# Layer-1 attention: one loop over 16 head pairs of two batches, with the projections as 64-column fillers

**Trace summary.** One profiled execution on the slowest core, in us unless ns is written; L12 is line 12 of the kernel. 1 busy time (PEld: TensorE's weight loads), 2 busy tenths in 40 slices (PEclk: granted clock), 3 DMA queues, 4 the chain that ended last, 5 costly groups with the idle time before them and its releaser, 6 DMA issues.

```text
span 4579.2 us, 69489 instructions; the slowest of 8 cores (4540.6 to 4579.2 us)
## 1 busy us (share of the span) xinstructions
PE 4150.7 (91%) x25856; PEld 1968.7 (43%) x25856; DVE 2327.1 (51%) x3228; ACT 2138.3 (47%) x2683; POOL 226.6 (5%) x425
## 2 busy tenths in 40 slices
...
GB/s 159 142 154 135 143 158 125 174 154 154 157 143 105 132 155 157 124 106 24 6 28 33 25 43 131 33 1 24 33 28 29 136 47 47 47 41 40 47 47 37
DMA packets 161555, 401.09 MB, mean 88 GB/s; under 512 B 20295, under 2 KB 36807, under 8 KB 160713
## 3 DMA queue, kind: packets, MB, share of 16 engines
...
## 4 chain that ended last, share of the span: by engine, by line
PE 84%; DVE 4%; DVEq 4%; DMA 3%; issue 2%; another core or an unknown queue 1%; ACT 1%; ACTq 0%; SPq 0%
PE ps L1534 10%; PE ps L1564 10%; PE ps L902 10%; PE ps L860 9%; PE ps L1230 8%; PE ps L455 7%; PE ps L1217 7%; PE ps L1234 5%; PE ps L1293 3%; PE ps L1189 3%; PE ps L1178 2%; PE ps L895 2%; PE ps L1260 2%; DVEq L700 1%
## 5 line engine op out<-in xcount | busy, mean ns | idle before, releaser
L1321 ACT ACTIVATE Pr<-ps,shc 128x1024 bf16<-128x1024 f32 x1024 | 1108.9, 1117 | 159.5 <-PE ps L1217 111.4
L1580 ACT ACTIVATE h<-z 128x512 bf16<-128x512 f32 x256 | 161.2, 630 | 702.4 <-DVE z L1603 702.3
L860 PE MATMUL ps<-xnB,w1f 128*128 128x512 bf16 x2048 | 459.3, 382 | 23.1 <-DMA w1f<-s_w1t 14.1
L1534 PE MATMUL ps<-u,q 128*128 128x512 fp8e4 x2048 | 466.9, 382 | 10.4 <-DVE z L1603 5.5
L1230 PE MATMUL ps<-Pr,vk 128*64 128x512 bf16 x2048 | 418.8, 405 | 63.5 <-DVEq L1401 63.5
L902 PE MATMUL ps<-w2f,hT 128*128 128x512 fp8e4 x2048 | 447.2, 379 | 0.0
L1564 PE MATMUL ps<-u,q 128*128 128x512 fp8e4 x2048 | 447.2, 379 | 0.0
L938 ACT ACTIVATE hT<-ps,b1c 128x512 bf16<-128x512 f32 x256 | 175.1, 687 | 563.2 <-PE ps L860 559.2
L1217 PE MATMUL ps<-qT,kT 64*128 64x512 bf16 x2048 | 402.0, 388 | 11.4 <-ACT Pr L1321 2.3
L1234 PE MATMUL ps<-Pr,onesb 128*64 128x512 bf16 x2048 | 395.8, 382 | 0.0
L860 PEld LDWEIGHTS ps<-xnB,w1f 128*128 128x128 fp8e4 x2048 | 198.4, 98 | 258.9 <-issue 36.4
...
## 6 DMA issues: line engine op xcount, KB each, us to landing
wna<-L_ffn_W POOLq DMA_DIRECT2D x128, 512.0 KB, 4.3
wnb<-L_ffn_W POOLq DMA_DIRECT2D x128, 512.0 KB, 6.3
...
```

The lines of the kernel that those rows point to most:

```text
L860: mm = t.matmul(o, K.w1f[:, ft * D + j * P:ft * D + (j + 1) * P], xb[:, :, j, :], start=j == 0, stop=j == 7)
L1321: a.activation(K.Pr[i % NP][:], bank(K, 2 * (i % 2), 2), AF.Exp, bias=K.shc[:], scale=0.125).then_inc(S.a_ex, 1)
L1534: mm = t.matmul(bank(K, n % 2).rearrange("p (a b) -> p a b", a=4), K.q1[it % 3][:, j * P:(j + 1) * P], w1[:, 4 * fc:4 * fc + 4, j, :], sta ...
```

**Old kernel.**

| what | value |
| --- | --- |
| median of the runs | 4569.54 us |
| profiled execution: its own time | 4580.29 us |
| its span, slowest core (core 1) | 4579.2 us |
| TensorE busy | 4150.7 us (91%) |
| VectorE busy | 2327.1 us (51%) |
| ScalarE busy | 2138.3 us (47%) |
| chain that ended last: TensorE | 84% |
| chain: L1230, L1217, L1234 | 8%, 7%, 5% |
| TensorE before L1230, on VectorE's copy of the sums | 63.5 us |
| VectorE per V tile: L1346 (two of), L1350, L1352 | 691, 1225, 1220 ns each |
| phase 3: first work to the loads of phase 4 | 1916.6 to 3594.3 us of the span |

**Task.**

```python
q, k, v = (proj(Wq), proj(Wk), proj(Wv))
scores = jnp.einsum('bhqd,bhkd->bhqk', q, k) * SCALE
attn = jax.nn.softmax(scores, axis=-1)
out = jnp.einsum('bhqk,bhkd->bhqd', attn, v)
dot = jnp.sum(out * v, axis=-1, keepdims=True)
v_norm_sq = jnp.sum(v * v, axis=-1, keepdims=True) + EPS
out = out - xsa_scale * (dot / v_norm_sq) * v
out = out.transpose(0, 2, 1, 3).reshape(B, S, D_MODEL)
return jnp.einsum('bsd,ed->bse', out, Wo)
```

**Modification.** Phase 3 is called once. A unit is one head pair of one batch, 64 iterations long; 16 units make one loop of 1024 iterations. Ahead of it stand only the first half of V of batch 0 and K and Q of unit 0 (24 groups); K and Q of the next unit, V in halves, the transposes of the normed V (U), the sums for the correction (D) and the output projection (W) are all fillers in the loop, planned in `p3_plan` by chunk: 0 to 8 groups of 8 pieces in a chunk of 16 iterations. Sixteen W groups stay behind the loop. Every piece is two matmuls of 64 columns, one for each half of the columns, into PSUM banks 6 and 7 in turn. VectorE takes all groups out of PSUM (ScalarE took K and the first Q before); it copies both sums in one operation. The W groups have four load buffers in place of two; the exponentials' outputs six in place of eight.

```diff
-    for bi in (0, 1):
-        phase3(K, bi)
-        end_phase(K)
+    phase3(K)
+    end_phase(K)
...
-NP = 8
+NP = 6
+NU = 16
+NS = NU * 64
+NXH = 4
+def p3_plan(K):
+    K.wins = []
+    for m in range(64):
+        K.wins.append([])
+    for u in range(NU):
+        b, p = divmod(u, 8)
+        g = [("U", u, 0), ("U", u, 1)]
+        if p in (2, 3, 6, 7) and u < 14:
+            half = (u + 2) // 4
+            g += [("V", half, 8 * (p % 2) + t) for t in range(8)]
+        if u < 15:
+            g += [(c, u + 1, k) for k in range(4) for c in "KQ"]
+        if u in (8, 9):
+            g += [("W", 0, 16 * (u - 8) + t) for t in range(16)]
+        sizes = {2: (2, 0, 0, 0), 10: (3, 3, 3, 1), 18: (5, 5, 6, 2), 26: (7, 7, 7, 5)}[len(g)]
+        for c in range(4):
+            K.wins[4 * u + c], g = g[:sizes[c]], g[sizes[c]:]
+    K.wins[62] = [("W", 1, t) for t in range(8)]
+    K.wins[63] = [("W", 1, t) for t in range(8, 16)]
+    K.pro = [("V", 0, t) for t in range(16)] + [(c, 0, k) for k in range(4) for c in "KQ"]
+    K.F = {}
+    for g in K.pro:
+        K.F[g] = len(K.F)
+    for m in range(64):
+        if m >= 1:
+            K.F[("D", m - 1, 0)] = len(K.F)
+        for g in K.wins[m]:
+            K.F[g] = len(K.F)
+    K.F[("D", 63, 0)] = len(K.F)
+    K.tail = [("W", 1, t) for t in range(16, 32)]
+    for g in K.tail:
+        K.F[g] = len(K.F)
+def p3_pieces(K, i):
+    if i < 5:
+        return []
+    m, r = divmod(i - 5, 16)
+    if m > 63:
+        return []
+    if r == 0:
+        return [(("D", m - 1, 0), 0)] if m >= 1 else []
+    g = K.wins[m]
+    n = 8 * len(g)
+    span = 8 if m % 4 == 3 and len(g) <= 2 else 15
+    lo, hi = n * min(r - 1, span) // span, n * min(r, span) // span
+    return [(g[k // 8], k % 8) for k in range(lo, hi)]
...
+def p3_pe(K):
+    pe, S, t = K.pe, K.S, K.nc.tensor
...
+    for g in K.pro:
+        for j in range(8):
+            p3_pe_piece(K, g, j)
+    for i in range(NS + 6):
+        if i < NS:
+            u, qc, kt = i // 64, i // 16 % 4, i % 16
+            if i % 64 == 0:
+                pe.wait_ge(S.v_fe, K.F[("Q", u, 3)] + 1)
+            if i >= 2:
+                pe.wait_ge(S.a_ex, i - 1)
+            b0 = 2 * (i % 2)
+            for par in (0, 1):
+                rows = slice(par * 64, par * 64 + 64)
+                mm = t.matmul(bank(K, b0 + par), K.kT[u % 2][rows, kt * P:(kt + 1) * P],
+                              K.qT[u % 2][rows, qc * 512:(qc + 1) * 512], start=True, stop=True)
+            mm.then_inc(S.p_qk, 1)
+        if LAG <= i < NS + LAG:
+            p3_pe_av(K, i - LAG)
+        for g, j in p3_pieces(K, i):
+            p3_pe_piece(K, g, j)
+    p3_pe_piece(K, ("D", 63, 0), 0)
+    for g in K.tail:
+        for j in range(8):
+            p3_pe_piece(K, g, j)
+def p3_pe_av(K, i):
...
+    if kt == 0:
+        pe.wait_ge(S.v_od, i // 16)
+        pe.wait_ge(S.v_fe, K.F[("V", u // 4, 15)] + 1)
...
+def p3_pe_piece(K, g, j):
+    pe, S, t = K.pe, K.S, K.nc.tensor
+    kind, u, n = g
+    f = K.F[g]
+    bk = 6 + f % 2
+    if j == 0:
+        pe.wait_ge(S.v_fe, f - 1)
+    o = bank(K, bk)
+    last = j == 7
+    for par in (0, 1):
+        hs = slice(par * 64, par * 64 + 64)
+        if kind in "KQ":
+            xb = p3_xk(K, u // 8, 4 * n)
+            pe.wait_ge((S.wk_ld if kind == "K" else S.wq_ld)[u % 2], 16 * (u // 2 + 1))
+            w = (K.wk if kind == "K" else K.wq)[u % 2]
+            mm = t.matmul(o[hs].rearrange("p (a b) -> p a b", a=4),
+                          w[:, j * P + par * 64:j * P + par * 64 + 64], xb[:, :, j, :],
+                          start=j == 0, stop=j == 7, skip_group_check=True)
+        elif kind == "V":
+            xb = p3_xk(K, u // 2, n)
+            pe.wait_ge(S.wv_ld, 16 * (u + 1))
+            wv = K.wvT.ap().rearrange("p (i j r) -> p i j r", i=4, j=8)
+            mm = t.matmul(o[hs].rearrange("p (a b) -> p a b", a=4),
+                          xb[:, n % 4, j, hs], wv[:, :, j, :],
+                          start=j == 0, stop=j == 7, skip_group_check=True)
+        elif kind == "U":
+            pe.wait_ge(S.v_ut, 2 * u + n + 1)
+            c = (8 * n + j) * P
+            mm = t.transpose(t16(K, bk, BF16)[hs, j * P:(j + 1) * P],
+                             K.utok[:, c + par * 64:c + par * 64 + 64], K.ident[:])
+        elif kind == "W":
+            tt, hf = n // 2, n % 2
+            pe.wait_ge(S.wo1_ld, 16)
+            pe.wait_ge(S.v_at, 32 if u == 0 else 61 + n // 8)
+            w = K.woT.ap().rearrange("p (i j r) -> p i j r", i=8, j=8)
+            c = ((8 * u + j) % 10) * 2048 + tt * P + par * 64
+            mm = t.matmul(o[hs].rearrange("p (a b) -> p a b", a=4),
+                          K.at[:, c:c + 64], w[:, 4 * hf:4 * hf + 4, j, :],
+                          start=j == 0, stop=j == 7, skip_group_check=True)
+        else:
+            pe.wait_ge(S.v_pr, u + 1)
+            last = True
+            mm = t.matmul(o[hs], K.blk[:, hs], K.prod[:], start=True, stop=True,
+                          skip_group_check=True)
+    if last:
+        mm.then_inc(S.p_f, 1)
+def p3_se(K):
+    se, S, a = K.se, K.S, K.nc.scalar
+    p3_se_norm(K, 0)
+    for i in range(NS):
+        se.wait_ge(S.p_qk, i + 1)
+        if i >= NP:
+            se.wait_ge(S.p_av, i - NP + 1)
+        a.activation(K.Pr[i % NP][:], bank(K, 2 * (i % 2), 2), AF.Exp,
+                     bias=-14.0, scale=0.125).then_inc(S.a_ex, 1)
+        if i % 256 == 64 * 3 + 46 and i < 768:
+            p3_se_norm(K, i // 256 + 1)
+def p3_ve(K):
+    ve, S, v = K.ve, K.S, K.nc.vector
...
+    for g in K.pro:
+        p3_ve_take(K, g)
+        if g == ("V", 0, 15):
+            for hf in (0, 1):
+                p3_ve_utok(K, 0, hf)
+    for i in range(NS + 6):
+        if i % 16 == 1 and 17 <= i < NS + 2:
+            p3_ve_end(K, (i - 17) // 16)
+        for g, j in p3_pieces(K, i):
+            if j == 7 or g[0] == "D":
+                p3_ve_take(K, g)
+        if i % 64 in (58, 61) and i // 64 < 15:
+            p3_ve_utok(K, i // 64 + 1, (i % 64 - 58) // 3)
+    p3_ve_take(K, ("D", 63, 0))
+    for g in K.tail:
+        p3_ve_take(K, g)
+def p3_ve_end(K, m):
+    ve, S, v = K.ve, K.S, K.nc.vector
+    u, qc = divmod(m, 4)
+    ve.wait_ge(S.p_av, 16 * (m + 1))
+    v.drain()
+    v.tensor_copy(K.OD[:], bank(K, 4, 2)).then_inc(S.v_od, 1)
+    v.drain()
+    v.tensor_tensor(K.prod[:], K.OD[:, 0:512], K.uT[u % 2][:, qc * 512:(qc + 1) * 512],
+                    ALU.mult).then_inc(S.v_pr, 1)
+def p3_ve_take(K, g):
+    ve, S, v = K.ve, K.S, K.nc.vector
+    kind, u, n = g
+    f = K.F[g]
+    ps = bank(K, 6 + f % 2)
+    ve.wait_ge(S.p_f, f + 1)
+    if kind in "KQ":
+        ve.wait_ge(S.p_qk, 64 * (u - 1))
+        dst = (K.kT if kind == "K" else K.qT)[u % 2]
+        v.tensor_copy(dst[:, n * 512:(n + 1) * 512], ps).then_inc(S.v_fe, 1)
+    elif kind == "V":
+        ve.wait_ge(S.p_av, 64 * (4 * u - 2))
+        s0 = 4 * u % 6
+        vk = K.vk.ap().rearrange("p (s k) -> p s k", s=6)[:, :, n * P:(n + 1) * P]
+        src = ps.rearrange("p (s k) -> p s k", s=4)
+        k = min(4, 6 - s0)
+        if k < 4:
+            v.tensor_copy(vk[:, 0:4 - k], src[:, k:4])
+        v.tensor_copy(vk[:, s0:s0 + k], src[:, 0:k])
+        v.drain().then_inc(S.v_fe, 1)
+        sq = K.vsq.ap().rearrange("p (s k) -> p s k", s=4)
+        if k < 4:
+            v.tensor_tensor(sq[:, k:4], vk[:, 0:4 - k], vk[:, 0:4 - k], ALU.mult)
+        v.tensor_tensor(sq[:, 0:k], vk[:, s0:s0 + k], vk[:, s0:s0 + k], ALU.mult)
+        v.drain()
+        if u >= 1:
+            ve.wait_ge(S.a_rsv, u)
+        v.tensor_reduce(K.ssq[:, 8 * n:8 * n + 8], K.vsq.ap().rearrange("p (h e) -> p h e", h=8),
+                        axis=AX.X, op=ALU.add).then_inc(S.v_ssq, 1)
+    elif kind == "U":
+        v.tensor_copy(K.uT[u % 2][:, n * D:(n + 1) * D],
+                      t16(K, 6 + f % 2, BF16)).then_inc(S.v_fe, 1)
+    elif kind == "W":
+        k = 32 * u + n
+        ve.wait_ge(S.xh_ld[k % NXH], 16 * (k // NXH + 1))
+        v.tensor_tensor(K.xh[k % NXH][:], K.xh[k % NXH][:], ps, ALU.add).then_inc(S.v_fe, 1)
+    else:
+        ut = K.uT[u // 4 % 2][:, (u % 4) * 512:(u % 4 + 1) * 512]
+        v.scalar_tensor_tensor(K.tq[:], ps, K.nxs[:], ut, ALU.mult, ALU.mult).then_inc(S.v_fe, 1)
+        v.reciprocal(K.Rc[:], K.OD[:, 512:D])
+        v.drain()
+        v.tensor_tensor(K.tq[:], K.tq[:], K.OD[:, 0:512], ALU.add)
+        v.drain()
+        c = (u // 4 % 10) * 2048 + (u % 4) * 512
+        v.tensor_tensor(K.at[:, c:c + 512], K.tq[:], K.Rc[:], ALU.mult).then_inc(S.v_at, 1)
...
+def p3_sp(K):
...
+    load_x(0)
+    load_wv(0)
+    for n in (1, 2, 3):
+        load_x(n)
+    load_kq(0)
+    load_kq(1)
+    s.dma_start(K.woT.ap().rearrange("p (i c) -> p i c", i=8),
+                K.s_wT["L1_attn_Wo"].ap().rearrange("i p c -> p i c")).then_inc(S.wo1_ld, 16)
+    load_x(4)
+    load_x(5)
+    for k in range(NXH):
+        p3_sp_half(K, k, False)
```

(231 more changed lines are left out.)

132 lines of the change are left out of this document (8 added, 124 removed).

**After the run.** Change in run time: -3.8%.

The kernel became faster: the ratio to the time before is 0.9622, 95% interval 0.9525 to 0.9719. In most executions of the change, and in some of the other kernels, the cores of one die ran at a lower granted clock (the median of all executions of the change, 4761.55 us, is set by them), so every time from here on is of the executions without that: 4402.62 and 4406.81 us for the change, 4404.7 us in the middle. The kernel before, run again beside the experiments, took 4565.71 us in the median. All readings of profiles are of core 5, with a span of 4564.2 us before and 4392.4 us after.

What follows compares the result with a forecast made beforehand. TensorE was taken to bound phase 3: loop 1416 us plus about 20, about 20, 36 and 16 ahead, about 36 behind, sum 1544 against 1678, 134 less. Other phases unchanged: 4435 us, range 4375 to 4515.

Steps and rivals of the forecast that it cites:

- each change between matmuls of different form: Loop of phase 3: a step between two pairs of 64 columns costs TensorE 0.24 us, each change of form nearly 0.1 more.
- the second head: Phase 3: removed with the tail before it, 193.6 us, and most of the first, 172.9; their matmuls go into the loop.
- 1024 iterations without their pieces: Loop of phase 3: TensorE needs 0.87 us for each iteration without a filler, 891 us in all.
- 1728 full pieces: Loop of phase 3: 216 groups of 8 full pieces at about 0.22 us each, 380 us.
- transposes (0.056 each) and the correction's sums (0.216): Loop of phase 3: transposes and the 64 sums together take about 40 us.
- chunks with few pieces, bound by the exponential: Loop of phase 3: chunks with few pieces wait for the exponential of 1.117 us and lose about 45 us.
- wait for the copied sums: Loop of phase 3: the wait is shortened little and stays at about 60 us.
- pieces that find their bank not yet emptied: Loop of phase 3: pieces find their bank not yet taken by VectorE, about 20 us.
- the feared wait for VectorE behind its reciprocals: Loop: a reciprocal or V group ahead of the copy of the sums holds TensorE in each of 64 chunks; a smaller loss.
- The tail: Behind the loop of phase 3: 16 W groups with four buffers take about 36 us.
- The head: Ahead of the loop: about 20 us of loads, 36 for 16 V groups at VectorE's pace, 16 for K and Q.
- The side feared most: A piece's two 64-column halves don't overlap; 1728 pieces cost about 0.2 us more each, kernel about 4780 us.

**Why the prediction was right, and where its terms were off.**

Predicted were 4435 us with a range of 4375 to 4515 us; the change took 4402.62 and 4406.81 us (ratio 0.9622, 0.9525 to 0.9719). The direction and the mechanism were right: TensorE bounds phase 3, the attention of layer 1, each change between matmuls of different form costs it nearly 0.1 us, and the second head goes. The gain was larger than forecast: 167 us in phase 3 on core 5, where 134 had been expected. That the total came so near is in part luck: the loop came out 86 us shorter than forecast, the tail behind it 37 us longer, and the forecast had started from 1678 us for the phase on core 1, which core 5 does in 1656.

**The main cause, in two nearly equal halves.** TensorE bounds phase 3, and the change saves it work and waiting. (1) *Half-width fillers save one change of form in each iteration that has a filler.* The form is how the matmul's rows and columns divide TensorE's array: 64 by 128 for the scores, 128 by 64 for the others, 128 by 128 for a full-width filler. The matmuls with the values and with ones are pairs of 64 columns already; a filler of the same form follows after 0.22 us in place of 0.32. With this alone put into the kernel before, it took 4496 us in place of 4566 (ratio 0.9848, 0.9828 to 0.9867); with it alone taken out of the changed kernel, that rose from 4405 to 4489 us. (2) *The single loop removes idle time of TensorE.* With the loop alone, full-width pieces and the old bias, the kernel took 4496 us (0.9847, 0.983 to 0.9864), and TensorE's idle time in phase 3 fell from 164 to 95 us while its busy time stayed (1492 and 1489 us); 39 of the 69 us had been idle time between the two loops, in the first one's tail and the second head. Done one after the other, the parts add up to the 161 us of the whole: 70 for the loop, then 85 for the form (4495.55 to 4410.39 us), then 6 for the exponential's constant bias. The form is worth more in the single loop because 917 of its iterations carry a piece, where 766 carried a filler or the correction's sums before.

**That the loop is bound by TensorE and not by the exponentials** was right, and stronger than forecast. Times of an iteration on core 5 in us, medians of the distances between its first score matmul and the next one's, read from the traces, by the number of pieces or fillers in it (iterations with transposes left out):

| kernel | 0 | 1 | 2 | 3 | 4 |
| --- | --- | --- | --- | --- | --- |
| before | 1.003 | 1.197 | 1.413 | none | none |
| half-width form alone | 1.006 | 1.090 | 1.306 | none | none |
| single loop alone | 0.934 | 1.196 | 1.413 | 1.628 | 1.844 |
| single loop, constant bias, full-width | 0.875 | 1.196 | 1.412 | 1.628 | 1.844 |
| single loop, half-width, bias from a tile | 0.944 | 1.090 | 1.306 | 1.522 | 1.738 |
| the change | 0.875 | 1.090 | 1.306 | 1.522 | 1.738 |

A further piece adds 0.216 us, whole or in halves: none of it is hidden. Full-width pieces add about 0.106 us to an iteration that has any, whether one or four: the price is one per change, not one per matmul. The longer exponential, from a tile, is felt only in iterations without a piece or with one or two transposes. Before, a chunk of 16 iterations with two groups of 8 fillers and the sums took 20.42 us; now one with three groups takes 20.24.

**The loop's length** was forecast as 1436 us and is 1349.84. The terms, in us; those measured are estimates, from counts in the kernel's plan and the medians above, or the trace's waits:

| term | forecast | measured |
| --- | --- | --- |
| 1024 iterations without their pieces | 891 | 895 |
| 1728 full pieces | 380 | 373 |
| transposes (0.056 each) and the correction's sums (0.216) | 40 | 28 |
| chunks with few pieces, bound by the exponential | 45 | under 2, in the rest |
| wait for the copied sums | 60 | 49 |
| pieces that find their bank not yet emptied | 20 | 2.5 |
| rest | none | 2 |

The step that failed is the wait for the exponential: an iteration without a piece was to wait 1.117 us for it. That is an exponential's length and not the distance between two. They came every 1.00 us before, and every 0.90 us with the constant bias. An iteration without a piece then took 0.875 us in the median, what TensorE needs for it; with the old bias the loop took 1355.1 us from its first to its last scores in place of 1347.8, so 7 us more and not 45. VectorE emptied the banks in time. The waits of TensorE in the loop after, the longest four:

```profile
PE ps L1241 <- DVE OD L1374: 49.0, 62, 1.6
PE ps L1274 <- DVE uT_ L1411: 2.5, 2, 1.2
PE ps L1219 <- ACT Pr_ L1314: 1.1, 1, 1.1
PE ps L1219 <- DVE qT_ L1390: 0.9, 1, 0.9
```

The wait for the copied sums, forecast at about 60 us, is 49.0; the feared wait for VectorE behind its reciprocals didn't come.

**The tail** was forecast as 36 us for 16 output groups with four buffers and took 72.83 us. The forecast of that term was half of what it measured, though the tail before had taken 44.32 us for 9 groups with two buffers. The timeline of core 5 there, one period, and what the DMA queue's engine, SyncE (SP), waited for in the whole tail:

```profile
3389.11 0.69 DVE L1416 TENSOR_TENSOR xh_<-xh_,ps 128x512 f32<-128x512 f32 x1 [3.05 <-DMA xh_<-s_x]
3389.74 0.32 SPq L1489 DMA_DIRECT2D xh_<-s_x  x1
...
3389.95 1.92 PE L1295 MATMUL ps<-woT,at 128*64 128x512 bf16 x16 [1.82 <-DVE xh_ L1416]
3390.15 0.38 SPq L1486 DMA_DIRECT2D s_x<-xh_  x1
3392.88 0.69 DVE L1416 TENSOR_TENSOR xh_<-xh_,ps 128x512 f32<-128x512 f32 x1 [3.08 <-DMA xh_<-s_x]
3393.51 0.32 SPq L1489 DMA_DIRECT2D xh_<-s_x  x1
```

```profile
SPq L70 <- DMA s_x<-xh_: 55.6, 20, 4.7
```

A group comes about every 3.7 us, and what ends VectorE's wait is the load of the next half of the residual; the matmuls need 1.92 us. The trace shows what sets this pace. SyncE works in the order of the program: it issues a store (3390.15), waits until it has landed because the next load goes into the same buffer, issues that load (3393.51), and only then comes to the next store. So one store is on its way at a time, and four buffers don't help: SyncE spends 55.6 of the 72.83 us waiting for stores. Another order of these transfers wasn't tried.

**The head** was forecast as 72 us and took 66.58. **The side feared most**, that the two halves of a piece would run one after the other (4780 us), did not happen: a pair starts every 0.215 us.

**The exponential's bias** was not in the forecast at all. The constant in place of a tile shortens it from 1.12 to 1.03 us; with the tile put back the kernel took 4410.39 us, some 6 us more and no more than that, because TensorE bounds every iteration that has a full piece.
